# A recommendation model on one core: VectorE's long subtractions cut into pieces of 256 columns

## The chip, the core and the metric

The kernel runs on one core of a Trainium2 chip. Its engines work at the same time, each through its own list of instructions, and wait for one another by semaphores: TensorE (PE in the rows) multiplies and transposes, VectorE (DVE) and ScalarE (ACT) do elementwise work, GpSimd (POOL) here only issues gathers, SyncE (SP) issues the plain transfers. The metric is device time in microseconds (us) of one execution; the number that counts is the median of a few runs.

## What is computed

For 2048 samples: a dense vector of 13 numbers goes through three layers (13 to 512 to 256 to 128, each with ReLU) to x. Each of 26 tables of 12500 rows of 128 numbers gives one row by index. The dot products of all pairs among these 27 vectors (351 of them) and x itself go through two layers of 1024 and one of width 1.

```
x = relu(dense_x @ bot_w0.T + bot_b0)
x = relu(x @ bot_w1.T + bot_b1)
x = relu(x @ bot_w2.T + bot_b2)
ly = vmap(lambda W, idx: W[idx])(emb_W, lS_i)
T = concatenate([x[:, None, :], transpose(ly, (1, 0, 2))], axis=1)
Z = einsum('bid,bjd->bij', T, T)
R = concatenate([x, Z[:, _LI, _LJ]], axis=1)
z = relu(R @ top_w0.T + top_b0)
z = relu(z @ top_w1.T + top_b1)
p = sigmoid(z @ top_w2.T + top_b2)
```

## The kernel before

The batch is cut into 8 tiles of 256 samples, a tile into two halves of 128. For each half GpSimd issues 26 gathers, one for each table (`gather_unit`, line 359): a gather reads one column of 128 row numbers from `row_now` in SBUF and brings 128 rows of 512 bytes into its slot of `ring`. That is 8 x 2 x 26 = 416 gathers. The ring has one slot for each table, so from the 27th gather on GpSimd waits, unit by unit (four tables, the last two), until TensorE has transposed (`turn`, line 641) what stood in those slots.

TensorE transposes each unit, ScalarE and VectorE copy it into `vecs`, TensorE forms the dot products (line 688), and then come the two wide layers (line 630). The order of all steps on TensorE, ScalarE and VectorE is written out by hand: a `PROLOGUE` with the three bottom layers for all samples and the first transposes, a `FIRST` tile, a loop over six tiles (`BODY`) and a `LAST` one. GpSimd and SyncE have programs of their own.

Products are taken with split operands: a number is kept as a rounded high part and the rest, its low part. ScalarE makes the high part by a copy, and VectorE the low part by a subtraction (`low_of`, line 475). All weights and the dense inputs pass through `split` in this way once: 17 staged blocks (`RAW`), of 1024 columns but for `bot_w0` (512) and `bot_w2` (256). The low part of the second bottom layer's result is made by the same helper, once for each of four rounds of 512 samples, two chunks of 512 columns at a time. In each tile `take_x` makes the low part of x, 256 columns. In all of these both inputs lie in SBUF. Other VectorE work on the way reads PSUM (`banks`, `turned`) for one input or its only one; `weigh` at line 540 (two SBUF inputs, 512 columns, 32 times) belongs to the last layers.

Of the kernel before, what the change touches and what calls it, by code (L numbers as in the profile page):

```python
# [39 lines left out]
M1, M2, MT = BOT1 // P, BOT2 // P, TOP // P  # L40
# [122 lines left out]
def dlrm(nc, indices, tables, dense, bot_w0, bot_w1, bot_w2, top_w0, top_w1, columns, top_b1, top_w2, out):  # L163
    table_rows = tables.rearrange("t r d -> (t r) d")
    ctx = ExitStack()
    with ctx:
# [3 lines left out]
        def sem(name):  # L170
            return ctx.enter_context(nc.semaphore(name))
# [13 lines left out]
        def early(name, shape, dt=F32R):  # L185
            at = next_at[0]
            words = 1
            for n in shape[1:]:
                words *= n
            next_at[0] += 4 * words  # L190
            return nc.alloc_sbuf_tensor_at(name, shape, dt, offset=at)
# [6 lines left out]
        h1 = early("h1", [P, 2, M2, ROUND])  # L198
        relu = early("relu", [P, 2, ROUND], F32)
# [33 lines left out]
        high_made, low_made = sem("high_made"), sem("low_made")  # L233
# [17 lines left out]
                ("bot2", 0, P, M2 * D), ("dense", 1, 96, STAGED)]  # L251
               + [("top0", k, P, TOP) for k in range(4)] + [("top1", k, P, TOP) for k in range(MT)])
        RAW_DMAS = [3 if nrows == 96 else 1 for _, _, nrows, _ in RAW]

        def raw_parts(n):

            kind, k, nrows, ncols = RAW[n]
            slot = staged[0:nrows, n % SLOTS, 0:ncols]
            if kind == "bot0":
                return slot, w_bot0[:, :], None  # L260
            if kind == "dense":
                return slot, dense_hlh[:, k * STAGED:(k + 1) * STAGED], None
            if kind in ("bot1", "bot2"):
                w = w_bot1 if kind == "bot1" else w_bot2
                return slot, *(w[:, s, :, :].rearrange("p k m -> p (k m)") for s in range(2))
            w = w_top0 if kind == "top0" else w_top1
            return slot, w[:, 0, k, :], w[:, 1, k, :]
# [14 lines left out]
        def dots_in(src, q):  # L282

            groups = src[32 * q:32 * q + (32 if q < 3 else FEATURES), :, :].rearrange("i b (g c) -> i (b g) c", g=4)
            return groups[:, :, q * TABLES:(q + 1) * TABLES]

        def dots_out(n, q):
            return dots[32 * q:32 * q + (32 if q < 3 else FEATURES), :, 8 * n:8 * n + 8].rearrange("i j g -> i g j")

        def pairs_in(src, bank, a):  # L290
            block_ = src[:, bank, :].rearrange("p (a q i) -> p a q i", a=4, q=4)
            return block_[:, a % 4, :, 2 * a + 1:FEATURES]

        def pairs_out(a):
            return pairs[:, :, START[a]:START[a] + WIDTH[a]]

        def flat_a_in(src, parity):
            return src[:, 0, :].rearrange("p (q e g) -> p e q g", q=4, e=2)[:, parity]

        def flat_b_in(src, parity):  # L300
            return src[64:128, 1, :].rearrange("p (q e g) -> p e q g", q=4, e=2)[:, parity]

        def by_q(samples):
            return samples.rearrange("p (q g) -> p q g", q=4)
# [6 lines left out]
        def z0_use(n, part):  # L311

            return z0[:, part, 2 * n:2 * n + 2, :]
# [158 lines left out]
        def _(dve):  # L472
            def low_of(low, value, high):

                return nc.vector.scalar_tensor_tensor(low, value, 1.0, high.bitcast(F32), ALU.mult, ALU.subtract)  # L475

            def make_rows(rows_out, lo, hi, steps):


                part = rows[:, lo:hi, :].rearrange("p h t -> p (h t)")  # L480
                count = (hi - lo) * TABLES
                nc.vector.tensor_scalar(wrap[:, 0:count], part, 0.0, float(ROWS), ALU.is_lt, ALU.mult)\
                  .then_inc(rows_step, 1)
                dve.wait_ge(rows_step, steps + 1)
                nc.vector.scalar_tensor_tensor(part, part, float(ROWS - 1), wrap[:, 0:count], ALU.min, ALU.add)\
                  .then_inc(rows_step, 1)
                dve.wait_ge(rows_step, steps + 2)
                return nc.vector.scalar_tensor_tensor(rows_out, part, 0.0, base[:, lo * TABLES:hi * TABLES],
                                                      ALU.max, ALU.add)
# [8 lines left out]
            for h in range(HALVES):  # L498
                make_rows(row_now[h][:, :].bitcast(I32), h, h + 1, 2 * h).then_inc(row_ready[h], 1)
# [13 lines left out]
            def split(n):  # L513
                slot, high, low = raw_parts(n)
                dve.wait_ge(high_made, n + 1)
                if RAW[n][0] == "bot0":
                    low, high, slot = high[64:96], high[64:96], slot[64:96]
                elif RAW[n][0] == "dense":
                    low, high, slot = high[32:64], high[32:64], slot[32:64]
                low_of(low, slot, high).then_inc(low_made, 1)  # L520

            def turn(n, t):
                if n % 2:
# [7 lines left out]
            def relu_low(low, src, high):  # L531

                return nc.vector.scalar_tensor_tensor(low, src, 0.0, high.bitcast(F32), ALU.max, ALU.subtract)  # L533

            def weigh(bank, src, steps):

                nc.vector.tensor_tensor(hidden[:, bank, :], src[:, bank, :], b1_rows[:, bank, :], ALU.add)\  # L537
                  .then_inc(dve_step, 1)
                dve.wait_ge(dve_step, steps + 1)
                return nc.vector.scalar_tensor_tensor(  # L540
                    weighed[:, bank, :], hidden[:, bank, :], 0.0, w2_rows[:, bank, :],
                    ALU.max, ALU.mult, accum_out=sums[:, bank:bank + 1])

            def use(kind, n, number, src, acts, steps, column):


                dve.wait_ge(filled, number + 1)
                if kind in ("bottom0", "flat", "top0"):
                    dve.wait_ge(act_done, acts)
                if kind == "bottom0":  # L550
                    m = n % 2 * 2
                    out0 = h0[:, n // 2 % 2, :, m:m + 2, :]
                    last = relu_low(out0[:, 1], src[:, :, :], out0[:, 0])
                elif kind == "bottom1":
                    bias = cols[:, COL_B1 + 1:COL_B1 + 2]
                    nc.vector.tensor_scalar(relu[:, 1, :], src[:, 1, :], bias, 0.0, ALU.add, ALU.max)
                    nc.vector.tensor_scalar(h1[:, 0, 1, :], src[:, 1, :], bias, 0.0, ALU.add, ALU.max)\
                      .then_inc(dve_step, 1)
                    dve.wait_ge(act_done, acts)
                    dve.wait_ge(dve_step, steps + 1)  # L560
                    last = low_of(h1[:, 1, :, :], relu[:, :, :], h1[:, 0, :, :])
                elif kind == "dot":
                    for q in (2, 3):
                        last = nc.vector.tensor_copy(dots_out(n, q), dots_in(src, q))  # L564
                elif kind == "pairs":
                    for a in ((4, 5, 6, 7), (12,))[n]:
                        last = nc.vector.tensor_copy(pairs_out(a), pairs_in(src, 1, a))
                elif kind == "flat":
                    for e in range(2):
                        nc.vector.tensor_tensor(by_q(flat_a[:, 1, e, :]), flat_a_in(src, e),  # L570
                                                by_q(flat_a[:, 0, e, :].bitcast(F32)), ALU.subtract)
                        half = flat_b[64 * e:64 * e + 64]
                        last = nc.vector.tensor_tensor(by_q(half[:, 1, :]), flat_b_in(src, e),
                                                       by_q(half[:, 0, :].bitcast(F32)), ALU.subtract)
                elif kind == "top0":
                    last = relu_low(z0_use(n, 1), src[:, :, 0:TILE], z0_use(n, 0))
                elif kind == "top1":
                    weigh(1, src, steps).then_inc(dve_step, 1)
                    dve.wait_ge(dve_step, steps + 2)
                    last = nc.vector.tensor_tensor(logits[:, bass.ds(column, 1)], sums[:, 0:1],  # L580
                                                   sums[:, 1:2], ALU.add)
                last.then_inc(dve_done, 1)
# [289 lines left out]
```

## Time and profile before

| what | value |
|---|---|
| median of 3 runs | 590.21 us (589.76 to 590.47) |
| the profiled execution: its own time | 592.2 us |
| its span, from the first instruction to the last | 590.4 us |
| PE busy | 506.4 us, 86% of the span |
| DVE busy | 258.0 us, 44% |
| ACT busy | 202.6 us, 34% |
| POOL busy | 403.7 us, 68% |
| mean granted TensorE clock | 0.955 of full speed |

Busy time says which engine works most, not which one the others wait for. The chain of work that ended last, followed back from the end, says what the time was spent on in sequence. In the rows "issue" is time in which an engine waited for nothing that the profile shows.

### The profile page before, as it was taken

To read this page: it belongs to the slowest core of one execution; us is meant where nothing else is said; L and a number is where in the kernel's file an instruction comes from. 1 tells how busy PE (TensorE), PEld (TensorE's weight loads), DVE (VectorE), ACT (ScalarE), POOL (GpSimd) and SP (SyncE) were. 2 spreads that over 40 slices of the span, in tenths; PEclk is the share of its full clock that TensorE was granted. 3 is DMA by queue.
4 is the path that set the end of the run, shared out by engine and by line. 5 is a ranking of instruction groups with operands and counts; after the bars stand their busy time and mean duration, and the time that the engine had idled before them with its cause. 6 is when DMAs were issued, how large, how long until landed. Compare 5 with 4: busy or idle time off the path is not lost.

```text
span 590.4 us, 8984 instructions
## 1 busy us (share of the span) xinstructions
PE 506.4 (86%) x3280; PEld 450.6 (76%) x3280; DVE 258.0 (44%) x475; ACT 202.6 (34%) x368; POOL 403.7 (68%) x423
## 2 busy tenths in 40 slices
PE   1997585998799987897889878997789889998997
PEld 0786575997789776886789677986688678977885
DVE  3985645253344344334254343534425244434313
ACT  3463655231425043232424143323323142503200
POOL 6777777777777777777777777777777777770000
PEclk9997866899899999999899999999999999998999
DMA  7754643333333333333333333333333333330000
GB/s 184 228 123 86 191 86 50 54 51 54 52 54 54 53 55 49 53 53 54 51 52 53 52 52 53 51 52 54 52 55 49 53 52 51 53 53 11 2 0 2
DMA packets 16640, 36.71 MB, mean 62 GB/s; under 512 B 7504, under 2 KB 7760, under 8 KB 16624
## 3 DMA queue, kind: packets, MB, share of 16 engines
q0 software_dynamic: 13312, 27.29, 29.6%
q1 hardware_dynamic: 3312, 9.20, 5.2%
q8 instruction: 11, 0.18, 0.1%
q14 instruction: 5, 0.04, 0.0%
HBM read 36.46 MB, written 0.01 MB: 62 GB/s over the span
## 4 chain that ended last, share of the span: by engine, by line
POOL 54%; PE 20%; issue 18%; DMA 3%; DVE 2%; ACT 1%; POOLq 1%; SPq 1%; DVEq 0%
POOL ring L359 54%; PE banks L630 14%; PE banks L688 3%; DMA ring<-tables,row_now 2%; PE turned L641 1%; DMA staged<-dense 1%; PE banks L678 1%; PE banks L694 0%; POOLq L381 0%; DVE w_top L475 0%; ACT w_top L399 0%; SPq L328 0%; ACT dots L427 0%; ACT h L417 0%; POOLq L386 0%
## 5 line engine op out<-in xcount | busy, mean ns | idle before, releaser
L359 POOL DMA_INDIRECT ring<-tables,row_now x416 | 402.5, 968 | 128.0 <-issue 125.0
L630 PE MATMUL banks<-w_top,z 128*128 128x512 f32 x768 | 194.9, 405 | 0.0
L630 PEld LDWEIGHTS banks<-w_top,z 128*128 128x128 f32 x768 | 143.2, 192 | 28.0
L688 PE MATMUL banks<-vecs 128*123 128x104 f32 x1024 | 120.8, 278 | 2.9 <-ACT vecs L408 1.5
L688 PEld LDWEIGHTS banks<-vecs 128*123 128x123 f32 x1024 | 119.5, 196 | 5.0 <-ACT x_all L423 2.2
L641 PE MATMUL turned<-ident,ring 128*128 128x128 f32 x416 | 67.9, 286 | 53.9 <-DMA ring<-tables,row_now 50.2
L404 ACT ACTIVATE vecs<-turned 128x512 f32<-128x512 f32 (+1 forms) x56 | 56.7, 1013 | 137.5 <-PE turned L641 137.1
L641 PEld LDWEIGHTS turned<-ident,ring 128*128 128x128 f32 x416 | 50.2, 147 | 67.6 <-issue 48.2
L427 ACT ACTIVATE dots<-banks 32x208 f32<-32x208 f32 x128 | 67.0, 523 | 73.9 <-PE banks L688 73.0
L564 DVE COPY dots<-banks 32x208 f32<-32x208 f32 (+1 forms) x128 | 66.8, 522 | 40.3 <-PE banks L688 39.0
L525 DVE COPY vecs<-turned 128x512 f32<-128x512 f32 (+1 forms) x56 | 55.9, 998 | 48.3 <-PE turned L641 47.7
L630 PE MATMUL banks<-flat_a,w_top 128*128 128x256 f32 x384 | 57.5, 287 | 0.0
L537 DVE TENSOR_TENSOR hidden<-banks,b_rows 128x512 f32<-128x512 f32 x32 | 22.1, 692 | 78.2 <-PE banks L630 78.0
L533 DVE SCALAR_TENSOR_TENSOR z<-banks,z 128x512 fp32r<-128x512 f32 x32 | 22.1, 692 | 74.2 <-ACT z L439 74.2
L439 ACT ACTIVATE z<-banks 128x512 fp32r<-128x512 f32 x32 | 19.1, 598 | 98.6 <-PE banks L630 98.6
L630 PEld LDWEIGHTS banks<-flat_a,w_top 128*128 128x128 f32 x384 | 51.7, 195 | 0.0
L630 PE MATMUL banks<-x,w_top 128*128 128x256 f32 x192 | 36.6, 300 | 3.5 <-issue 2.3
L630 PE MATMUL banks<-h,w_bot 128*128 128x512 f32 x120 | 32.1, 418 | 4.0 <-DVE h L475 2.3
L630 PE MATMUL banks<-flat_b,w_top 128*128 128x256 f32 x192 | 34.1, 287 | 0.0
L630 PEld LDWEIGHTS banks<-x,w_top 128*128 128x128 f32 x192 | 28.0, 196 | 5.3 <-issue 2.9
L630 PEld LDWEIGHTS banks<-h,w_bot 128*128 128x128 f32 x120 | 23.3, 200 | 10.0 <-issue 2.8
L630 PEld LDWEIGHTS banks<-flat_b,w_top 128*128 128x128 f32 x192 | 28.3, 196 | 0.0
(52 smaller groups left out, 218.7 us busy)
## 6 DMA issues: line engine op xcount, KB each, us to landing
ring<-tables,row_now POOLq DMA_INDIRECT x416, 3.4
staged<-top_w SPq DMA_DIRECT2D x12, 512.0 KB, 4.0
staged<-dense SPq DMA_DIRECT2D x6, 128.0 KB, 5.4
staged<-bot_w SPq DMA_DIRECT2D x1, 512.0 KB, 6.1
b_rows<-top_b SPq DMA_DIRECT2D x1, 512.0 KB, 5.5
w_rows<-top_w SPq DMA_DIRECT2D x1, 512.0 KB, 6.4
staged<-bot_w SPq DMA_DIRECT2D x3, 64.0 KB, 2.2
rows<-indices SPq DMA_DIRECT2D x1, 182.0 KB, 2.5
```

What stands on the lines that cost most here:

```text
L359: nc.gpsimd.indirect_dma_start(out=ring[:, f, :], out_offset=None, in_=table_rows, in_offset=bass.IndirectOffsetOnAxis(ap=row_now[h][:, f: ...
L404: nc.scalar.activation(vecs_out(n), turned_in(n), ACT.Copy).then_inc(act_kept, 1)
L427: last = nc.scalar.activation(dots_out(n, q), dots_in(src, q), ACT.Copy)
L439: last = nc.scalar.activation(z0_use(n, 0), src[:, :, 0:TILE], ACT.Relu)
L525: nc.vector.tensor_copy(vecs_out(n), turned_in(n)).then_inc(dve_kept, 1)
L533: return nc.vector.scalar_tensor_tensor(low, src, 0.0, high.bitcast(F32), ALU.max, ALU.subtract)
L537: nc.vector.tensor_tensor(hidden[:, bank, :], src[:, bank, :], b1_rows[:, bank, :], ALU.add)\
L564: last = nc.vector.tensor_copy(dots_out(n, q), dots_in(src, q))
L630: ins = nc.tensor.matmul(dst, w, v, start=first and k == 0, stop=last and k == len(terms) - 1)
L641: last = nc.tensor.transpose(turned[n % 2][:, c, :], ring[:, UNITS[u][0] + c, :], ident[:, :])
L678: last = nc.tensor.matmul(dst[:, c, :], w_bot0[:, chunk(n % 2 * 2 + c)], dense_hlh[:, start:start + ROUND], start=True, stop=True)
L688: last = nc.tensor.matmul(dst[0:DOT_ROWS, g // 4, g % 4 * P:g % 4 * P + 4 * TABLES], group.rearrange("p q f -> p (q f)")[:, 0:DOT_ROWS], g ...
```

## The change

`lows_of` makes a low part in pieces of 256 columns, one `low_of` behind the other with no wait between them; the semaphore is raised by the last piece. `split` and the second bottom layer use it. `take_x` (256 columns) and all other instructions are as before.

```
+            def lows_of(low, value, high):
+
+                for at in range(0, value.shape[1], 256):
+                    piece = slice(at, at + 256)
+                    last = low_of(low[:, piece], value[:, piece], high[:, piece])
+                return last
...
-                low_of(low, slot, high).then_inc(low_made, 1)
+                lows_of(low, slot, high).then_inc(low_made, 1)
...
-                    last = low_of(h1[:, 1, :, :], relu[:, :, :], h1[:, 0, :, :])
+                    for m in range(M2):
+                        last = lows_of(h1[:, 1, m, :], relu[:, m, :], h1[:, 0, m, :])
```

On VectorE's list, before, in the middle of the prologue (`h_57` is the second bottom layer's result, `h_56` the first one's, `w_top` a block of the wide layers' weights):

```order
L556 TENSOR_SCALAR relu<-banks,cols 128x512
L557 TENSOR_SCALAR h_57<-banks,cols 128x512
L475 SCALAR_TENSOR_TENSOR h_57<-relu,h_57 128x1024
L533 SCALAR_TENSOR_TENSOR h_56<-banks,h_56 128x1024
L475 SCALAR_TENSOR_TENSOR w_top<-staged,w_top 128x1024
L525 COPY vecs<-turned 128x4x4x32
```

The same place now (line numbers behind 475 are 7 or 8 higher):

```order
L563 TENSOR_SCALAR relu<-banks,cols 128x512
L564 TENSOR_SCALAR h_57<-banks,cols 128x512
L475 SCALAR_TENSOR_TENSOR h_57<-relu,h_57 128x256 x4
L540 SCALAR_TENSOR_TENSOR h_56<-banks,h_56 128x1024
L475 SCALAR_TENSOR_TENSOR w_top<-staged,w_top 128x256 x4
L532 COPY vecs<-turned 128x4x4x32
```

Nothing is moved past anything else: each row of 1024 columns has become four rows of 256 in its place. The lists of the other engines are the same as before.

## Rows read from the trace of the kernel before

**Rows 1.** The page: the span, busy times, and the chain that ended last.

```profile
span 590.4 us, 8984 instructions
...
PE 506.4 (86%) x3280; PEld 450.6 (76%) x3280; DVE 258.0 (44%) x475; ACT 202.6 (34%) x368; POOL 403.7 (68%) x423
...
POOL 54%; PE 20%; issue 18%; DMA 3%; DVE 2%; ACT 1%; POOLq 1%; SPq 1%; DVEq 0%
```

**Rows 2.** The page's costliest group: count, busy us, mean ns, idle us before.

```profile
L359 POOL DMA_INDIRECT ring<-tables,row_now x416 | 402.5, 968 | 128.0 <-issue 125.0
```

**Rows 3.** The chain's end: start us, us, what.

```profile
531.58 2.45 DMA ring<-tables,row_now
...
534.08 0.44 PE turned L641 x2
...
553.02 33.54 PE banks L630 x192
```

**Rows 4.** Groups of instructions on POOL, 4.7 to 95 us.

```profile
L359 POOL DMA_INDIRECT ring<-tables,row_now x66 | 70.6, 1070 | 20.1 <-issue 19.2 <-PE turned L641 0.9
```

**Rows 5.** The same from 95 to 533 us.

```profile
L359 POOL DMA_INDIRECT ring<-tables,row_now x350 | 331.7, 948 | 106.7 <-issue 106.1 <-PE turned L641 0.6
```

**Rows 6.** POOL in order of time: start us, us, what [idle before].

```profile
6.11 1.07 POOL L359 DMA_INDIRECT ring<-tables,row_now  x1 [0.31 <-issue]
...
20.77 1.27 POOL L359 DMA_INDIRECT ring<-tables,row_now  x1 [0.30 <-issue]
...
34.13 1.99 POOL L359 DMA_INDIRECT ring<-tables,row_now  x1 [0.30 <-issue]
...
40.22 0.95 POOL L359 DMA_INDIRECT ring<-tables,row_now  x1 [0.30 <-issue]
...
42.73 0.94 POOL L359 DMA_INDIRECT ring<-tables,row_now  x1 [0.30 <-issue]
...
57.11 1.70 POOL L359 DMA_INDIRECT ring<-tables,row_now  x1 [0.30 <-issue]
...
64.30 0.94 POOL L359 DMA_INDIRECT ring<-tables,row_now  x1 [0.30 <-issue]
...
70.88 0.99 POOL L359 DMA_INDIRECT ring<-tables,row_now  x1 [0.30 <-issue]
```

**Rows 7.** VectorE in order of time over the same stretch.

```profile
20.68 0.54 DVE L485 SCALAR_TENSOR_TENSOR rows<-rows,hidden 128x364 int32<-128x364 int32 x1
21.25 0.54 DVE L488 SCALAR_TENSOR_TENSOR rows<-rows,weighed 128x364 int32<-128x364 int32 x1
...
26.89 1.22 DVE L533 SCALAR_TENSOR_TENSOR h<-banks,h 128x1024 fp32r<-128x1024 f32 x1
28.03 1.22 DVE L475 SCALAR_TENSOR_TENSOR w_top<-staged,w_top 128x1024 fp32r<-128x1024 f32 x1
...
34.07 1.23 DVE L475 SCALAR_TENSOR_TENSOR h<-relu,h 128x1024 fp32r<-128x1024 f32 x1
...
42.77 1.23 DVE L475 SCALAR_TENSOR_TENSOR h<-relu,h 128x1024 fp32r<-128x1024 f32 x1
...
56.77 1.22 DVE L475 SCALAR_TENSOR_TENSOR w_top<-staged,w_top 128x1024 fp32r<-128x1024 f32 x1 [3.56 <-ACT w_top L399]
...
64.28 1.27 DVE L475 SCALAR_TENSOR_TENSOR w_top<-staged,w_top 128x1024 fp32r<-128x1024 f32 x1
```

**Rows 8.** Line 475's instructions: ns min/median/max, first and last start, forms.

```profile
L475 DVE SCALAR_TENSOR_TENSOR w_top<-staged,w_top x12: 1215/1226/1271, 28.0 to 91.9; 128x1024 fp32r<-128x1024 f32 x12
L475 DVE SCALAR_TENSOR_TENSOR x<-x_all,x x8: 403/426/429, 70.7 to 515.6; 128x256 fp32r<-128x256 f32 x8
...
L475 DVE SCALAR_TENSOR_TENSOR h<-relu,h x4: 1225/1225/1225, 25.8 to 51.0; 128x1024 fp32r<-128x1024 f32 x4
L475 DVE SCALAR_TENSOR_TENSOR w_bot<-staged,w_bot x3: 416/682/1226, 5.7 to 16.7; 32x512 fp32r<-32x512 f32 x1, 128x1024 fp32r<-128x1024 f32 x1, 128x256 fp32r<-128x256 f32 x1
L475 DVE SCALAR_TENSOR_TENSOR dense_hlh<-staged,dense_hlh x2: 1215/1216/1216, 10.7 to 21.9; 32x1024 fp32r<-32x1024 f32 x2
```

**Rows 9.** Line 540's, in the same form.

```profile
L540 DVE SCALAR_TENSOR_TENSOR weighed<-hidden,w_rows x32: 691/693/694, 131.1 to 587.3; 128x512 f32<-128x512 f32 x32
```

**Rows 10.** TensorE in order of time: the first transposes.

```profile
23.74 0.60 PE L641 MATMUL turned<-ident,ring 128*128 128x128 f32 x4
```

**Rows 11.** TensorE's waits, 100 to 590 us: us in total, times, longest.

```profile
PE turned L641 <- DMA ring<-tables,row_now: 45.7, 34, 2.8
```

**Rows 12.** The same, 100 to 285 us.

```profile
PE turned L641 <- DMA ring<-tables,row_now: 16.9, 14, 2.7
```

## The prediction

> **What bounds the kernel now.** I read the page first, then the chain that ended last, then GpSimd's list. TensorE is the busiest engine, yet the chain lies on GpSimd for 54% of the span, and another 18% is "issue" [rows 1]. The costliest group explains both: 416 gathers, one behind the other, 402.5 us busy, and 128.0 us idle before them, of which 125.0 was spent waiting for nothing the profile shows: 0.30 us between any two [rows 2]. Where a gather has no trouble it takes 0.95 us, so the train moves at one gather per 1.25 us. The chain's end confirms that this train sets the time: the last gather is issued at 531.58, its rows land 2.45 us later, the last transposes start 0.04 us after that, and what follows is TensorE's tail [rows 3]. In between TensorE waited 45.7 us for rows [rows 11], so it is not the bound. A microsecond off the train anywhere is a microsecond off the end, as long as TensorE keeps up.
>
> **Where the train loses time.** From 4.7 to 95 us the 66 gathers have a mean of 1070 ns, from there on 350 have 948 [rows 4, 5]: 66 x 0.122 = 8.1 us lost early. Set the long gathers beside VectorE's list. The gather at 34.13 takes 1.99, that is 1.04 too long; at 34.07 VectorE had begun a subtraction with both inputs in SBUF, ending at 35.30. The gather at 57.11 is 0.75 too long under the one of 56.77 to 57.99 [rows 6, 7]. In both, the gather is held until 0.13 us before the subtraction's end, counted on the gather's own clock (35.30 - 34.13 - 1.04 = 0.13; 57.99 - 57.11 - 0.75 = 0.13). The other side: the gather of 42.73 began 0.04 before a subtraction, that of 64.30 began 0.02 after one, and neither was held; in the second case VectorE was, by 0.04 (1.27 for 1.23) [rows 6 to 8]. So each gather needs something once, near its start and for some 0.05 us, that such a subtraction occupies from about 0.03 us behind its start to 0.13 us before its end; who comes first has it. VectorE's work behind 95 us has nearly always an input in PSUM, and the mean of 948 there [rows 5] says that such work does not hold gathers.
>
> **What the change removes.** There are 12 + 4 + 1 + 2 = 19 subtractions of 1024 columns [rows 8]. Of the 8.1 us three other holds account for 0.12 (the 512 columns of bot_w0, gather at 6.11), 0.32 (row arithmetic, 20.77) and 0.04 (x, 70.88) [rows 6], which leaves 7.6 us. The model gives about that: one operation of 1.23 us blocks 1.07 us, a gather starts every 1.25, so it is met with chance 0.86 and holds 0.535 on average, 0.46 each, 8.7 for 19.
>
> **What it adds on the train.** A subtraction of 256 columns takes 0.42 (0.416 to 0.429 undisturbed, [rows 8]). Behind an operation with no wait VectorE's next one starts 0.08 before the end (26.89 + 1.22 = 28.11, the next at 28.03 [rows 7]), so pieces follow each other every 0.34. One piece then blocks from 0.03 to 0.29, 0.26 us, and from 0.29 to 0.37 nothing blocks: 0.08 us, more than the 0.05 that a gather needs. This opening is not shown by any row, since no two such operations stand back to back without a wait. The nearest rows are the pair at 20.68 and 21.25, with 0.03 us between them: the gather of 20.77 got in between, for it was held 0.32, to the end of the first and not of the second [rows 6, 7]. Bounds: if the opening works always, a group of four costs 4 x 0.26 / 1.25 x 0.13 = 0.108 us, 19 of them 2.0 us; if never, the group acts as one operation of 3 x 0.34 + 0.42 = 1.44 us (a rival, below). I take the first, by that nearest row. Gain: 7.6 - 2.0 = 5.6 us.
>
> The Trainium skill (SBUF — State Buffer, SBUF: two separate sides) says that VectorE with two SBUF inputs and a GpSimd instruction reading SBUF exclude each other, and that whoever starts first keeps the port for its whole instruction. The trace agrees for VectorE as holder. It disagrees for the gather as holder: the subtraction at 42.77, 0.04 into a gather of 0.94, took its usual 1.23 [rows 6, 7]. By the rule each piece that finds a gather running would wait for its end (the third rival).
>
> **Small terms.** The three other holds (0.48) would by the same reckoning be 0.05 (two pieces), 2 x 0.06 and 0.03: 0.2 in all, gain 0.3. Line 540's operations (0.69 us, blocking 0.53, [rows 9]) cost 0.11 each if they fall at random, but now hardly anything, as the mean of 948 shows [rows 5]: they are tied to the gathers through the rows that TensorE waits for. When the train comes earlier by 5 us TensorE is no longer waiting for it in the first two tiles, and 8 of them fall anywhere: loss 0.9. The seven later x operations: 7 x 0.03 = 0.2 loss. Sum: 5.6 + 0.3 - 0.9 - 0.2 = 4.8 us.
>
> **What is hidden.** VectorE's groups become 1.44 - 1.23 = 0.21 us longer, 19 x 0.21 = 4.0 us, all before 95 us, and with them TensorE's steps that wait for low parts. The train feels this only through the freed ring slots. The first slot to be reused is freed at 24.34 [rows 10] for the 27th gather, at 40.22 [rows 6]: 15.9 us of cover, and no later unit has less. In all, gathers follow a transpose's signal with no more than the usual 0.30 between them: 0.9 us of idle time up to 95 us, 0.6 behind [rows 4, 5]. TensorE, up to 4.8 + 4.0 us behind the train at 95 us, catches up out of its waits for rows: 16.9 us up to 285, 45.7 in all [rows 11, 12]. By the last tile it waits for rows again, and the tail behind 534.08 is as long as before.
>
> The profiled span is 590.4 (its own time 592.2), the median 590.21; I take 4.8 off each: span 585.6, median 585.4.
>
> **Rivals.**
> No opening: VectorE passes what it holds from piece to piece, since the next starts 0.08 before the last ends. For it: that overlap. Against it: the 0.13 before the end at which a lone one lets go, and the pair at 20.68. A group of 1.44 then blocks 1.28 us, longer than the 1.25 between gathers: each group holds one, by 0.64 x 1.28 / 1.25 = 0.66, 12.5 us for 19; scaled by measured over modelled (7.6 / 8.7) 10.9. Against 7.6 that is 3.3 to 4.9 more, with the small terms' 0.8 4.1 to 5.7: 594.3 to 595.9, say 595. It decides only where no boundary opens: with one in the middle there are two runs of 0.76, each blocking 0.60 and costing 0.144, 5.5 us for 19.
>
> One opening in three: that last case. Gain 7.6 - 5.5 - 0.8 = 1.3: 588.9.
>
> VectorE too long: a piece that finds a gather running waits for its end. Then each group lets in one gather and stands behind it for up to 0.95: 19 x 0.95 = 18 us on VectorE, 22 with the 4.0. The cover of 15.9 is used up, and the ring's slots come 6.1 us late for the train: 585.4 + 6.1 = 591.5. For it there is only the 0.04 by which the subtraction at 64.28 was longer; against it the one at 42.77, which ran its 1.23 under a gather. The other way to this rival is a higher price of pieces. The Trainium skill (VectorE: DVE Perf Modes, The TRN2 errata) speaks against small tiles: a fixed cost for each instruction, hence 512 elements or more. By its formula a group would be 3 x 58 cycles at 0.96 GHz longer, an estimate of 0.18 us; the trace's starts agree with 0.21, and that is covered.
>
> The train no longer in step: the 26 of line 540's 32 operations that lie under gathers all fall at random, 2.9 instead of 0.9: gain 2.8, 587.4. That is the worst of the forecast's own cases. The best: pieces that cost 1.0 and nothing lost at line 540 and x, 7.6 + 0.3 - 1.0 = 6.9, 583.3.
>
> **Chances.** The forecast (583.2 to 588) 0.80; no opening 0.10; one opening 0.06; VectorE too long 0.04. Less than 0.2% either way (1.2 us) can't be told from no change. Faster: 0.80 and half of the one-opening case, 0.83; same 0.05; slower 0.12. The range runs from 583.2 to 589.0 and takes in that half: about 0.81.
>
> **What would show it.** In the profile after, gathers up to 95 us have a mean near 948 + 2200/66 = 981 ns (2.0 and 0.2 us of holds), and none under a group of pieces is held longer than 0.3 us; the pieces start every 0.34; the last gather is issued near 526.8; the gaps of 0.30 stay. A gather of 1.9 or more, held from the first to the last piece, would mean no opening. Waits of gathers for transposes, beyond 0.30, would mean that VectorE's added time came through. A mean over 948 behind 95 us would be line 540 out of step.

## The result, and the profile after

The changed kernel takes 584.14 us (median of 4 runs, 583.44 to 584.86) against 590.15 (4 runs, 589.76 to 590.47): ratio 0.9899, 95% interval 0.9881 to 0.9916. It is 6.0 us faster; 4.8 was forecast. Repeated on another chip (again256 below) it was 4.2 us faster, 585.22 against 589.46. The profiled execution took 584.31, its span 582.5.

The page of the changed kernel: the span, the busy times, the chain that ended last and the costliest group.

```profile
span 582.5 us, 9042 instructions
...
PE 506.2 (87%) x3280; PEld 451.7 (78%) x3280; DVE 262.3 (45%) x533; ACT 202.3 (35%) x368; POOL 397.4 (68%) x423
...
POOL 55%; issue 18%; PE 18%; DVE 3%; ACT 2%; DMA 1%; POOLq 1%; SPq 1%; DVEq 0%
...
L359 POOL DMA_INDIRECT ring<-tables,row_now x416 | 396.2, 952 | 128.0 <-issue 125.6
```

The chain is still GpSimd's [rows 1]. The gathers are 6.3 us shorter in all (402.5 before, [rows 2]), and the idle time between them is the same 128.0. VectorE is 4.3 us busier, and its share of the chain is 3% where it was 2% [rows 1]. That is no wait of a gather: the chain joins GpSimd only at a gather of 94.56 (before, at one of 72.17), which begins the usual 0.30 behind the one before it, just after some transpose ends. The transpose that a gather needs, the one that frees its slot of the ring, ended 10.0 us or more before it in every case. By stretches, the groups of instructions on GpSimd from 4.7 to 95 us, and then from 95 to 533:

```profile
L359 POOL DMA_INDIRECT ring<-tables,row_now x71 | 69.3, 976 | 21.6 <-issue 21.0 <-PE turned L649 0.6
```

```profile
L359 POOL DMA_INDIRECT ring<-tables,row_now x345 | 326.8, 947 | 105.1 <-issue 104.5 <-PE turned L649 0.6
```

The mean up to 95 us fell from 1070 to 976 [rows 4], and 71 gathers stand there where 66 stood. What a hold looks like now: GpSimd in order of time, the longest of them, with an undisturbed one between.

```profile
35.47 1.09 POOL L359 DMA_INDIRECT ring<-tables,row_now  x1 [0.30 <-issue]
...
43.17 0.94 POOL L359 DMA_INDIRECT ring<-tables,row_now  x1 [0.30 <-issue]
44.42 1.17 POOL L359 DMA_INDIRECT ring<-tables,row_now  x1 [0.30 <-issue]
...
88.05 1.18 POOL L359 DMA_INDIRECT ring<-tables,row_now  x1 [0.30 <-issue]
```

VectorE at the same places; a row with x4 is one group of four pieces.

```profile
44.02 1.43 DVE L475 SCALAR_TENSOR_TENSOR h<-relu,h 128x256 fp32r<-128x256 f32 x4
...
87.99 1.43 DVE L475 SCALAR_TENSOR_TENSOR w_top<-staged,w_top 128x256 fp32r<-128x256 f32 x4 [0.57 <-ACT w_top L399]
```

A group of 1.43 us began at 87.99, and the gather of 88.05 is 0.23 too long (1.18 against 0.945): it was let in behind the first piece (87.99 + 0.42 - 0.13 = 88.28, 0.23 behind its start), not behind the group. The gather of 44.42 began 0.06 into the second piece of its group, at 44.36, and was let in behind that one. Setting every gather beside the single pieces, I find 20 that were held by one, each until 0.13 us before the end of the piece in which it began, none longer than 0.24.

The chain's end in the changed kernel:

```profile
525.22 2.51 DMA ring<-tables,row_now
...
527.77 0.44 PE turned L649 x2
...
545.14 33.54 PE banks L638 x192
```

The last gather is issued at 525.22, 6.4 us earlier than before [rows 3]. The profiled spans differ by more, 590.4 - 582.5 = 7.9, because the tail behind that gather was 58.8 us and is 57.3. That is the granted clock of the one profiled execution and not the change: two stretches of before (the last columns are the granted clock, the DMA share and GB/s), and the two that answer to them after.

```profile
528.00:540.00 12.00, 9.32 (x53) 7.71 (x51) 3.86 (x9) 1.80 (x3) 3.61 (x4) 0.86 0.18 27
534.00:560.00 26.00, 25.12 (x175) 23.00 (x176) 11.11 (x28) 8.24 (x23) 0.00 (x0) 0.93 0.01 2
```

```profile
521.00:533.00 12.00, 9.56 (x65) 8.10 (x64) 4.89 (x11) 2.07 (x3) 3.94 (x5) 1.00 0.18 27
527.00:553.00 26.00, 24.45 (x183) 22.63 (x184) 11.56 (x28) 8.80 (x23) 0.00 (x0) 1.00 0.01 3
```

Before, 0.86 and 0.93 of full speed are means over the two levels of 1.2 and 2.4 GHz; after, all of it ran at 2.4. The same changed kernel, profiled again in again256, had a tail of 58.7 us (584.2 - 525.49), and in the stretch that answers to the first one a clock of 0.86:

```profile
521.00:533.00 12.00, 9.28 (x49) 7.51 (x48) 3.85 (x9) 1.03 (x1) 4.21 (x5) 0.86 0.19 29
```

So the tail's length goes with the clock and not with the edit. In the 12 us ahead of this TensorE ran at 2.4 GHz and was busy for 9.4 us before, 9.8 after and 9.9 in again256, so it did much the same in all three. Why the clock fell in two of them is open, and so is how often it fell in the executions that were not profiled.

### The profile page after: what moved, and what is told of

It reads as the page before. It is cut to its first block, busy times and chain, and to the rows that moved or that the text cites. A ratio compares the mean times of both kernels' runs of the same rounds, so it can differ in the third digit from the quotient of the medians.

```text
span 582.5 us, 9042 instructions
## 1 busy us (share of the span) xinstructions
PE 506.2 (87%) x3280; PEld 451.7 (78%) x3280; DVE 262.3 (45%) x533; ACT 202.3 (35%) x368; POOL 397.4 (68%) x423
## 4 chain that ended last, share of the span: by engine, by line
POOL 55%; issue 18%; PE 18%; DVE 3%; ACT 2%; DMA 1%; POOLq 1%; SPq 1%; DVEq 0%
POOL ring L359 55%; PE banks L638 12%; PE banks L696 3%; DMA staged<-dense 1%; PE turned L649 1%; PE banks L702 1%; DVE w_top L475 1%; ACT w_top L399 1%; PE banks L686 1%; ACT dots L427 1%; DVE vecs L532 0%; POOLq L381 0%; DMA ring<-tables,row_now 0%; SPq L328 0%; DVE dots L572 0%
## 5 line engine op out<-in xcount | busy, mean ns | idle before, releaser
L359 POOL DMA_INDIRECT ring<-tables,row_now x416 | 396.2, 952 | 128.0 <-issue 125.6
L696 PEld LDWEIGHTS banks<-vecs 128*123 128x123 f32 x1024 | 118.1, 195 | 4.7 <-ACT x_all L423 2.2
L649 PEld LDWEIGHTS turned<-ident,ring 128*128 128x128 f32 x416 | 51.6, 149 | 55.6 <-issue 35.4
L578 DVE TENSOR_TENSOR flat_a<-banks,flat_a 128x256 fp32r<-128x256 f32 x16 | 6.8, 425 | 50.7 <-ACT flat_b L434 50.5
## 6 DMA issues: line engine op xcount, KB each, us to landing
staged<-dense SPq DMA_DIRECT2D x6, 128.0 KB, 5.6
```

What stands on the lines that cost most here:

```text
L359: nc.gpsimd.indirect_dma_start(out=ring[:, f, :], out_offset=None, in_=table_rows, in_offset=bass.IndirectOffsetOnAxis(ap=row_now[h][:, f: ...
L649: last = nc.tensor.transpose(turned[n % 2][:, c, :], ring[:, UNITS[u][0] + c, :], ident[:, :])
L696: last = nc.tensor.matmul(dst[0:DOT_ROWS, g // 4, g % 4 * P:g % 4 * P + 4 * TABLES], group.rearrange("p q f -> p (q f)")[:, 0:DOT_ROWS], g ...
```

## The experiments

Theory 1: a gather that meets a VectorE operation with two SBUF inputs waits for what is left of that one piece. Theory 2: the time came from other starts of VectorE's work, and the length of a piece is by the way. Two of the prediction's rivals, no opening between pieces and VectorE too long, stay on the list. The ratios are to the kernel before on the same chip; those chips gave 588.1 to 590.0 for it, so ratios and not times are compared. "Last gather" is its issue in the profile (531.58 before), a finer measure of the train than the time: two profiles of one kernel differ by 0.3 (525.22 above and 525.49; 523.97 and 523.73). Each mean and each last gather is from one execution; the four profiles with pieces of 256 in every long subtraction gave means of 972 to 981.

| run | pieces | median us | ratio (95%) | mean gather up to 95 us, ns | last gather, us |
|---|---|---|---|---|---|
| p512 | 512 | 585.75 | 0.9942 (0.9923 to 0.9961) | 995 | 525.99 |
| again256 | 256 | 585.22 | 0.9924 (0.9904 to 0.9945) | 981 | 525.49 |
| p128 | 128 | 587.39 | 0.9977 (0.9951 to 1.0003) | 994 | 527.18 |
| p64 | 64 | 602.50 | 1.0218 (1.0184 to 1.0251) | 1264 | 544.99 |
| p64w4 | 64, waits | 585.00 | 0.9918 (0.9891 to 0.9945) | 958 | 524.54 |
| splits256 | 256, h whole | 587.50 | 0.9970 (0.9947 to 0.9993) | 1021 | 528.67 |
| accum1 | whole, one input | 583.58 | 0.9905 (0.9874 to 0.9936) | 952 | 524.16 |
| copy1 | whole, one input, double rate | 587.20 | 0.9955 (0.9930 to 0.9981) | 999 | 527.35 |
| psum256 | 256 | 583.37 | 0.9903 (0.9871 to 0.9934) | 976 | 523.97 |
| psum256b | 256 | 584.18 | 0.9909 (0.9888 to 0.9930) | 972 | 523.73 |
| p64w4psum | 64, waits | 582.44 | 0.9905 (0.9881 to 0.9930) | 950 | 523.41 |

### Is it the two inputs in SBUF?

Run accum1 is the kernel before, and the long subtractions are replaced by an operation of the same length with one SBUF input (a copy with a running sum):

```
+            def one_input(low, value, col, part=0):
+
+                n = value.shape[0]
+                return nc.vector.tensor_scalar(low, value, 1.0, None, ALU.mult, ALU.add, accum_out=spare[part:part + n, col:col + 1])
...
-                low_of(low, slot, high).then_inc(low_made, 1)
+                one_input(low, slot, n, {"bot0": 64, "dense": 32}.get(RAW[n][0], 0)).then_inc(low_made, 1)
...
-                    last = low_of(h1[:, 1, :, :], relu[:, :, :], h1[:, 0, :, :])
+                    last = one_input(h1[:, 1, :, :], relu[:, :, :], len(RAW) + n)
```

> The kernel before, and the long subtractions of the weights, the dense inputs and the second bottom layer replaced by a copy with a running sum: as many columns, one SBUF input (the low parts are left out of the computation, and stand for the values themselves). Theory 1 (two SBUF inputs hold gathers): no gather is held by them, though each takes 1.2 us as before; the mean up to 95 us falls from 1070 to about 955 ns, and the time is 7.6 us lower, 582.5 to 583.5. Rival (any long VectorE operation in SBUF holds gathers): mean near 1060, time 590.

VectorE in accum1, and below it GpSimd over the same stretch:

```profile
85.03 1.22 DVE L481 TENSOR_SCALAR_CACHE_REDUCE w_top<-staged 128x1024 fp32r<-128x1024 f32 x1 [0.72 <-ACT w_top L400]
...
87.36 1.22 DVE L481 TENSOR_SCALAR_CACHE_REDUCE w_top<-staged 128x1024 fp32r<-128x1024 f32 x1
```

```profile
85.40 0.95 POOL L360 DMA_INDIRECT ring<-tables,row_now  x1 [0.30 <-issue]
...
87.90 0.94 POOL L360 DMA_INDIRECT ring<-tables,row_now  x1 [0.30 <-issue]
```

Operations of 1.22 us as before, gathers that begin 0.37 and 0.54 into them, and no hold. In all 17 gathers began under such an operation, and the longest took 0.949. The mean up to 95 us is 952 where 955 was expected; the last gather is 7.4 us earlier than before, and the time 6.4 us lower (ratio 0.9905) where 7.6 was expected. With a second SBUF input the same span of VectorE costs some 7.6 us of holds; without it, none. Theory 1 holds, and the rival that any long operation in SBUF would do is out. This operation is also another instruction than the subtraction; psum256 below changes one input alone.

Run copy1 does the same with a plain copy, `nc.vector.tensor_copy(low, value)`.

> The kernel before, and the same subtractions replaced by a plain copy of the values (the low parts are left out of the computation). One SBUF input, at the double rate that the trace shows for such work in SBUF (364 columns in 0.31 us), some 0.6 us each. Theory 1a (only two tensor inputs hold): no holds, 582.5 to 583. Theory 1b (the Trainium skill, SBUF - State Buffer: such double rate also uses what GpSimd shares): holds of up to 0.5 us stay, some 19 x 0.45 / 1.25 x 0.22 = 1.5 us in all, 584 to 584.5.

VectorE and then GpSimd in copy1 (the copies appear as CAST, 0.68 us for 1024 columns):

```profile
11.02 0.68 DVE L479 CAST dense_hlh<-staged 32x1024 fp32r<-32x1024 f32 x1 [4.93 <-ACT dense_hlh L399]
13.32 0.69 DVE L479 CAST w_bot<-staged 128x1024 fp32r<-128x1024 f32 x1 [1.62 <-ACT w_bot L399]
```

```profile
11.13 1.40 POOL L359 DMA_INDIRECT ring<-tables,row_now  x1 [0.30 <-issue]
12.83 1.31 POOL L359 DMA_INDIRECT ring<-tables,row_now  x1 [0.31 <-issue]
```

Both gathers were held, by 0.45 and 0.36, though the copy has one SBUF input. The second copy began 0.49 us after its gather, so it held something that a gather needs later on. A subtraction does not do that: in the kernel before, one began 0.48 us into a gather, which took its usual time.

```profile
68.05 0.95 POOL L359 DMA_INDIRECT ring<-tables,row_now  x1 [0.30 <-issue]
```

```profile
68.53 1.23 DVE L475 SCALAR_TENSOR_TENSOR w_top<-staged,w_top 128x1024 fp32r<-128x1024 f32 x1 [0.82 <-ACT w_top L399]
```

The Trainium skill (SBUF — State Buffer, Who interferes with whom) says that copies in a double-rate mode take what VectorE shares with GpSimd, reading and writing; the trace agrees that they hold gathers. Version 1b was right in kind and too small: a mean of 999 is some (999 - 948) x 70 = 3.6 us, of which 0.4 is the row arithmetic and x, so the copies made 3.2 to 3.4 where 1.5 was expected. Gathers that began under a copy were held by 1.9 us in all; the other 1.5 are seven gathers in which a copy began later, and the expectation had not counted those.

### Does the length of a piece set the hold?

```
-                for at in range(0, value.shape[1], 256):
-                    piece = slice(at, at + 256)
+                for at in range(0, value.shape[1], 512):
+                    piece = slice(at, min(at + 512, value.shape[1]))
```

> Pieces of 512 columns in place of 256. Theory 1 (a gather is held at most by what is left of one piece): a piece of 0.69 us blocks 0.53 of it, two in a group, 2 x 0.53 / 1.25 x 0.265 = 0.225 us for each of 19 groups, 4.3 us of holds where 256 columns left 2.1: the longest hold is about 0.55, the time is 2.2 us above that with 256, 586.3. Theory 2 (the gain came from other starts of VectorE's work, and not from the length of a piece): no order by size, anywhere from 583 to 590, and holds of over 0.6 us among them.

Measured: mean 995, (995 - 976) x 70 = 1.3 us more than with 256 where 2.2 was expected, the ratio 0.9942 where 0.9924 stands for 256 on another chip of this table. The intervals of these two ratios overlap, so the order rests on the gathers. The longest hold: GpSimd, and VectorE's group of two.

```profile
44.10 1.45 POOL L359 DMA_INDIRECT ring<-tables,row_now  x1 [0.30 <-issue]
```

```profile
44.04 1.29 DVE L475 SCALAR_TENSOR_TENSOR h<-relu,h 128x512 fp32r<-128x512 f32 x2
```

0.51 too long, the rest of the first piece (0.69 - 0.06 - 0.13 = 0.50). So far theory 1 has its order by size: 1070, 995, 976. Then it broke. The same edit with 128 and with 64:

> Pieces of 128 columns. Theory 1: a piece takes 0.29 us (the trace's durations grow by 1 ns for 0.96 columns over a fixed 0.157), blocks 0.13, starts every 0.21; eight in a group, 8 x 0.13 / 1.25 x 0.065 = 0.054 us each, 1.0 us of holds for 19: 583.1, no hold over 0.15. VectorE's groups become 1.76 us long, covered. Theory 2: no order by size.

> Pieces of 64 columns. Theory 1: a piece takes 0.224 us, blocks 0.064, 16 in a group, 0.026 us each, 0.5 us of holds for 19: 582.6 if VectorE's time is still covered. VectorE's groups are then 15 x 0.14 + 0.224 = 2.3 us, 1.1 over a single subtraction, 20 us for 19. The rival (VectorE too long): the 15.9 us of cover is used up, gathers wait for transposes with more than 0.30 us idle, and the time goes back up by some microseconds, 585 to 591.

Neither came out. With 64 columns the kernel is 13 us slower than before, and not for the reason that the rival gave: in its profile no gather waits for a transpose beyond the usual 0.30. It is the gathers themselves, whose last one is issued 13.4 us later than before. GpSimd in run p64, and VectorE's groups of sixteen:

```profile
41.06 3.00 POOL L359 DMA_INDIRECT ring<-tables,row_now  x1 [0.30 <-issue]
...
46.86 1.00 POOL L359 DMA_INDIRECT ring<-tables,row_now  x1 [0.30 <-issue]
48.17 1.59 POOL L359 DMA_INDIRECT ring<-tables,row_now  x1 [0.30 <-issue]
50.06 2.99 POOL L359 DMA_INDIRECT ring<-tables,row_now  x1 [0.30 <-issue]
```

```profile
40.99 2.24 DVE L475 SCALAR_TENSOR_TENSOR w_top<-staged,w_top 128x64 fp32r<-128x64 f32 x16
...
46.69 2.25 DVE L475 SCALAR_TENSOR_TENSOR h<-relu,h 128x64 fp32r<-128x64 f32 x16
...
50.00 2.24 DVE L475 SCALAR_TENSOR_TENSOR w_top<-staged,w_top 128x64 fp32r<-128x64 f32 x16
```

The gather of 41.06 is 2.05 too long: 41.06 + 2.05 + 0.13 = 43.24, the end of the whole group (40.99 + 2.24 = 43.23). That of 50.06 likewise. In the group of 46.69 the gather of 46.86 got in early (0.05), and the next, 48.17, was held to the end (48.17 + 0.64 + 0.13 = 48.94). Of 23 gathers held in p64, 19 waited for the end of the group. Sixteen of these began at the seventh piece or later, and three at the first piece of a group that VectorE had begun before its operation in front had ended (the groups of 40.99 and 50.00 are two). The four that got in began at the second or fifth piece of a group in front of which VectorE had paused. So with 64 columns the opening is missing far into a row of pieces, or where the row follows another operation without a pause. In p128 one of 21 met this, and it alone made up a third of that run's holds by pieces: GpSimd, and VectorE's group.

```profile
47.34 2.00 POOL L359 DMA_INDIRECT ring<-tables,row_now  x1 [0.30 <-issue]
```

```profile
46.83 1.69 DVE L475 SCALAR_TENSOR_TENSOR w_top<-staged,w_top 128x128 fp32r<-128x128 f32 x8
```

47.34 + 1.06 + 0.13 = 48.53, the group's end at 48.52. So the prediction's first rival, VectorE passing on what it holds, is real for short pieces: never in 20 with 256 columns (nor in 17 in again256), 1 in 21 with 128, 19 in 23 with 64. The other 20 of p128 come to 2.0 us, twice what was expected, and its weighing operations (line 547) held gathers by 1.8 us behind 95 us, against 0.9 in the changed kernel; both add to the miss of 583.1. The times of p128 spread from 585.11 to 590.19. That some executions met more such groups would explain it, but it is not shown: only one was profiled, and copy1 and splits256, whose profiles have no such hold, spread as much.

To see whether a run of short pieces is what closes the opening, p64w4 lets VectorE wait for the piece before after every fourth:

```
+                for at in range(0, value.shape[1], 64):
...
+                    if at % 256 == 192 and at + 64 < value.shape[1]:
+                        batches[0] += 1
+                        last.then_inc(batch_done, 1)
+                        dve.wait_ge(batch_done, batches[0])
```

> Pieces of 64 columns, with a wait for the piece before after every fourth (256 columns). Theory Q (pieces that short are taken up by VectorE one behind the other without an opening, and a wait opens it): no gather is held beyond the next wait, so none longer than about 0.6 us where batches stand alone, holds of 2 to 7 us in all against 22 without waits, 584 to 590. Rival (in the run with 64 columns VectorE's own 20 us more cost the time): VectorE is still longer here, so 602 or more.

GpSimd in run p64w4 from 4.7 to 95 us, and a group of sixteen on VectorE with three such waits in it:

```profile
L360 POOL DMA_INDIRECT ring<-tables,row_now x72 | 69.0, 958 | 21.9 <-issue 21.3 <-PE turned L656 0.6
```

```profile
56.93 2.56 DVE L478 SCALAR_TENSOR_TENSOR h<-relu,h 128x64 fp32r<-128x64 f32 x16
```

The mean falls from 1264 to 958, below that of 256 columns, though VectorE's groups are longer than in p64 (2.56 for 2.25). No gather was held over 0.23 by a group, and nearly all got in behind the piece in which they began. The holds by pieces come to 0.6 us, less than the 2 to 7 of theory Q: within four pieces behind a wait the opening is mostly there. The rival, that VectorE's added time cost the 13 us, is out. What closes the opening is a long run of short pieces with no wait among them. Why it closes, and why four pieces of 256 columns never closed it, is open: the overlap of 0.08 between pieces is the same, and the reckoning of the prediction gives both the same opening of 0.08 us.

### One part undone

Run splits256 keeps the second bottom layer's subtractions whole: `last = low_of(h1[:, 1, :, :], relu[:, :, :], h1[:, 0, :, :])`, as before.

> Only the weights and dense inputs in pieces of 256, the second bottom layer's four subtractions whole as before. Theory 1: its four hold 1.07 / 1.25 x 0.535 = 0.46 each instead of 0.11, 1.4 us more holds than with the whole change, 585.6, one or two gathers held by over 0.5 us and only there. Rival (theory 2, other starts): holds of that length elsewhere too.

GpSimd and VectorE in that run:

```profile
34.98 1.88 POOL L359 DMA_INDIRECT ring<-tables,row_now  x1 [0.30 <-issue]
...
43.67 1.89 POOL L359 DMA_INDIRECT ring<-tables,row_now  x1 [0.30 <-issue]
...
52.36 1.43 POOL L359 DMA_INDIRECT ring<-tables,row_now  x1 [0.30 <-issue]
```

```profile
34.81 1.23 DVE L475 SCALAR_TENSOR_TENSOR h<-relu,h 128x1024 fp32r<-128x1024 f32 x1
```

Long holds came back at the whole ones (0.93, 0.94, 0.48 and one of 0.15), 2.5 us in all where 0.5 stood with the whole change, and up to 95 us no gather elsewhere was held over 0.33. The ratio went from 0.9924 to 0.9970, 2.3 us on one chip where 1.4 was expected: its four met 2.5 us of holds, and not the 4 x 0.46 of chance. Theory 2 has nothing left.

### What is left to gain

With the sum of the last layer left in PSUM, the weighing operation (line 540 before, 547 after) has one SBUF input:

```
-                nc.vector.tensor_tensor(hidden[:, bank, :], src[:, bank, :], b1_rows[:, bank, :], ALU.add)\
+                nc.vector.tensor_tensor(src[:, bank, :], src[:, bank, :], b1_rows[:, bank, :], ALU.add)\
...
-                    weighed[:, bank, :], hidden[:, bank, :], 0.0, w2_rows[:, bank, :],
+                    weighed[:, bank, :], src[:, bank, :], 0.0, w2_rows[:, bank, :],
```

> The changed kernel, and the sum that the last layer weighs stays in PSUM, so that the multiply of 512 columns behind it has one input in SBUF and not two. Theory 1 (two SBUF inputs are what holds): the holds by that line, 0.87 us in the first two tiles and about 0.1 later, vanish, 583.2. Rival (any VectorE operation of that length that writes SBUF holds): they stay, 584.1.

> The kernel with the sum left in PSUM again, to be compared with the changed kernel on one chip. Its first run showed no hold by the weighing operations; with 0.9 us of such holds in the changed kernel it should be 0.7 to 1.0 us faster than that. Rival (they are off the path in part): no difference.

GpSimd and VectorE in the changed kernel, and then in psum256b, at a weighing operation:

```profile
129.70 1.33 POOL L359 DMA_INDIRECT ring<-tables,row_now  x1 [0.30 <-issue]
```

```profile
129.52 0.69 DVE L547 SCALAR_TENSOR_TENSOR weighed<-hidden,w_rows 128x512 f32<-128x512 f32 x1
```

```profile
291.48 0.94 POOL L359 DMA_INDIRECT ring<-tables,row_now  x1 [0.30 <-issue]
```

```profile
291.12 0.69 DVE L547 SCALAR_TENSOR_TENSOR weighed<-banks,w_rows 128x512 f32<-128x512 f32 x1
```

The instruction and its length are the same; only the input `hidden` in SBUF has become `banks` in PSUM. A gather that began 0.18 us into the first was held by 0.39, one that began 0.36 us into the second was not. Eleven gathers of the two runs began where the first would hold them, and none took over 0.95. Both runs have no gather over 1.0 us behind 95 us. On one chip psum256b took 584.18 and again256 585.22, 1.0 less as expected, the last gather at 523.73 and 525.49.

> The changed kernel once more, beside the others on one chip: ratio to before 0.990, the last gather issued near 525 us.

The ratio was 0.9924 (0.9904 to 0.9945), and the last gather was issued at 525.49.

> Both remedies: pieces of 64 columns with a wait after every fourth, and the sum left in PSUM. With either alone the last gather was issued near 524.5 and 523.8. Theory 1: what each left of holds goes away with the other, some 1 us less than the better one, last gather near 522.8, 582.5 to 583.3, ratio to before near 0.989. Rival (VectorE's longer groups, some 20 us more in all, now show): no faster than with the sum in PSUM alone, 584 or more, with gathers that wait for transposes.

The time, 582.44, is the one of theory 1, but on a chip that runs the kernel before in 588.11. The last gather at 523.41 and a ratio of 0.9905 beside 0.9909: no gain over the sum in PSUM alone can be told from it. The mean up to 95 us is 950, so the holds are nearly gone; the rest is in one row of GpSimd's.

```profile
107.69 0.94 POOL L360 DMA_INDIRECT ring<-tables,row_now  x1 [1.38 <-PE turned L656]
```

Here a gather waits 1.38 - 0.30 = 1.08 us for a transpose. That is the prediction's third rival by its second way, a higher price of pieces, at the point where it decides: some 20 us and more of added VectorE time use up the cover. In p64w4, whose train is a little later, the same gather still began 1.66 us behind the transpose that it needs. No gain sets the two versions apart, and pieces of 256 with the sum in PSUM need no such waits and leave VectorE more room.

## Why the prediction was right

The bound (GpSimd's train of gathers), the mechanism (a subtraction with two SBUF inputs holds a gather until 0.13 us before its end) and the direction were right, and the time lay in the range.

- The holds removed and added. Forecast: 7.6 us become 2.0, and three other early holds 0.48 become 0.2, a gain of 5.9 up to 95 us. Measured: (976 - 948) x 71 = 2.0 us are left of 8.1, a gain of 6.1. The opening that no row showed was there in 20 cases of 20.
- The small terms. Forecast: a loss of 0.9 at line 540 in the first two tiles and 0.2 at the x operations. These came at their size: gathers of 1.33, 1.07 and 1.30 under that line at 129.70, 136.33 and 142.71, some 0.87 us, and one of 1.11 at the x operation, 0.17. Yet the mean behind 95 us did not rise, it is 947 for 948 [rows 5], because two gains stand against them that the forecast put at nothing. "Hardly anything" of holds at line 540 before was in truth 0.56 us, the three gathers shown below the list; after the change no gather of those tiles is held there by more than 0.05, which is luck of the steps. And the ordinary gathers were 2 ns shorter (0.944 for 0.946), 345 x 0.002 = 0.7 us, for which no run gives a reason. So 1.1 us of loss became about none in this profile, and that is the 1.2 between 4.8 and 6.0. The repeat, with a gain of 4.2, lies on the other side of 4.8, so this difference is no larger than that between two measurements. The sign that the prediction named for line 540, a mean over 948 behind 95 us, was too coarse: the holds were there and the mean did not show them.
- The span. Forecast 585.6, measured 582.5: 1.6 of the 3.1 is the train (6.4 for 4.8), 1.5 the clock of the tail, which the forecast took to be as long as before.
- VectorE's 4.0 us more were covered. In the changed kernel every gather still has 0.30 before it, and the train's lead over the transposes fell from 15.9 to 10.0 us at the closest (a transpose that ends at 65.25, for the gather of 75.21). p64w4psum shows where that ends.
- No opening was given 0.10 for pieces of 256. It did not come there, but the reason given against it, the 0.13 at which a lone operation lets go, would have ruled it out for 64 columns too, and there it is the rule. That pieces of 256 fall on the right side was not known from any row; so that part was luck.

The three holds at line 540 in the kernel before, GpSimd in order of time:

```profile
332.08 1.00 POOL L359 DMA_INDIRECT ring<-tables,row_now  x1 [0.31 <-issue]
...
462.25 1.06 POOL L359 DMA_INDIRECT ring<-tables,row_now  x1 [0.31 <-issue]
...
472.37 1.35 POOL L359 DMA_INDIRECT ring<-tables,row_now  x1 [0.31 <-issue]
```

## What to carry to other kernels

Where GpSimd's indirect gathers set the pace, look for VectorE operations with two inputs in SBUF under them: each can hold one gather for nearly its whole length (1.05 of 1.23 us here), and that time comes straight off the end. Take one input from PSUM where it can be, use an operation with one SBUF input (but not a double-rate copy), or cut it into pieces of some 0.4 us; shorter pieces want a wait after every few. Look at the gathers' own durations after such a change, since cutting too finely cost 13 us here where 256 columns gained 4 to 6.

## What the runs showed of the hardware that had not been expected

A row of sixteen VectorE operations of 0.21 us with no wait among them holds a gather as if it were one of 2.24 us; with a wait after each fourth it does not. A plain copy of 1024 fp32 columns in SBUF, 0.69 us, holds a gather that had begun 0.49 us before it, by 0.36, where a subtraction that begins 0.48 us into a gather holds nothing. And a gather that comes first delays a subtraction little: of the changed kernel's 48 pieces of weights the longest took 0.469 us against a median of 0.420, of its 8 pieces of dense input 0.491 against 0.407.
